# Layer-1 linear attention and butterfly stage: two pipelines, or one joint pipeline

### What does this kernel compute?

```python
...
h = layernorm(x) * scale_a + shift_a
q, k, v = h @ W_Q, h @ W_K, h @ W_V           # 16 heads x 8
q, k = softmax(q, channels of a head), softmax(k, over heads)
o = per token: q (k^T v)                      # 8 x 8 sums for each token
x1 = x + gate_a * o
h = layernorm(x1) * scale_f + shift_f
g = gelu(butterfly(h @ W_exp) + bias)         # 128 -> 512, composed into one matrix, wu
y = butterfly(g) @ W_con + bias               # 512 -> 128, composed into one matrix, wd
out = x1 + gate_f * y
```

### What was edited?

The two pipelines become one (`pe_joint`, `act_joint`, `dve_joint`, `pool_joint`). Step n works on linear group n and on the butterfly of group n - 3 (its normalisation, `IN_LAG`) and n - 4 (its matmuls, `UP_LAG`); all steps are written out, with no hardware loop. The semaphores of the normalisation are counted in the order of the joint sequence (`lpos`, `bpos`). Banks 4 and 5 hold the logits and the butterfly's hidden tiles in turn, bank 3 the butterfly's output and its turned form in turn, bank 2 alone the values. TensorE turns `XB` and `X1` where they lie; the staging copies go. The butterfly's centring moves from VectorE to ScalarE. The products of the linear stage are cut into halves. The diff, cut to its core (the bodies of stages that only moved are left out):

```diff
-        lin = [ctx.enter_context(nc.semaphore(f"s_lin{n}")) for n in range(2)]
...
+        UP_LAG, IN_LAG = 4, 3
+
+        def lpos(m):
+            return Q0 + m + max(0, m - IN_LAG)
+
+        def bpos(m):
+            return Q0 + m + min(m + IN_LAG + 1, GROUPS)
...
+            def turn(m, par):
+                pe.wait_ge(s.x_in, m + 1)
+                pe.wait_ge(s.g_x, lpos(m))
+                for i in range(4):
+                    x = pe.transpose(PS[:, BANK_T, i * P:(i + 1) * P], XB[:, gtok(m) + i * P:gtok(m) + (i + 1) * P], ident[:, :])
+                x.then_inc(s.g_tp, 1)
...
+            def queries_keys(m, par):
...
+                pe.wait_ge(s.g_h, lpos(m) + 1)
                 within(pe, s.c_sub, 0, m * 2)
-                within(pe, s.c_v, 0, m - 1)
-                within(pe, s.c_kv, 0, (m - 1) * BY_POOL)
+                within(pe, s.d_g, 0, (m - UP_LAG + 1) * 4)
...
+            def values(m, par):
+                within(pe, s.c_v, 0, m)
+                within(pe, s.c_kv, 0, m * BY_POOL)
...
+            def up(m, par):
...
+                pe.wait_ge(s.c_sub, min(m + UP_LAG, GROUPS) * 2)
+                pe.wait_ge(s.g_h, bpos(m) + 1)
+                for j in range(4):
+                    within(pe, s.d_g, 0, m * 4 + (j - 1))
+                    pe.matmul(PS[:, 4 + j % 2, :], wu[:, j * P:(j + 1) * P], HFB[:, par, :], start=True, stop=True).then_inc(s.d_up, 1)
+
+            def down(m, par):
+                within(pe, s.d_g, 0, m * 4 + 4)
+                within(pe, s.d_o, 0, m)
+                for j in range(4):
+                    x = pe.matmul(PS[:, 3, :], wd[:, j, :], GD[:, par, j, :], start=(j == 0), stop=(j == 3))
+                x.then_inc(s.d_dn, 1)
...
+        def pe_joint(pe):
...
+            stages = ((0, down_weights, "mid"), (UP_LAG + 1, turn_out), (UP_LAG, up), (2, summed(2)), (2, summed(3)),
+                      (0, lambda m, p: pe_turn_back(pe, lpos(m), 0, p), "mid"), (IN_LAG, turn_x1), (UP_LAG, down), (0, queries_keys, "late"),
+                      (0, values, "late"), (1, summed(0), "late"), (1, summed(1), "late"), (IN_LAG, lambda m, p: pe_turn_back(pe, bpos(m), 0, p)), (-1, turn, "late"))
+            return Pipeline(pe, GROUPS, stages, GROUPS + UP_LAG + 1, 0, 2)
...
+        def act_joint(act):
...
+            stages = ((0, down_weights, "early"), (1, values, "early"), (1, exponentials, "early"), (UP_LAG + 1, outputs), (UP_LAG, gelus), (0, lambda m, p: act_center(act, lpos(m)), "early"),
+                      (0, scaled, "mid"), (IN_LAG, lambda m, p: act_center(act, bpos(m))), (IN_LAG, scaled_x1))
...
+        def dve_joint(dve):
...
+            stages = ((1, maxima, "early"), (0, lambda m, p: dve_stats(dve, lpos(m), 0, p), "early"), (1, sums, "early"), (1, products(0), "early"), (2, residual, "early"),
+                      (IN_LAG, lambda m, p: dve_stats(dve, bpos(m), 0, p)), (1, products(1), "early"), (UP_LAG, gated))
...
+            stages = ((0, lambda m, p: pool_shifts(pool, lpos(m)), "early"), (1, keys, "early"), (1, queries(0), "early"), (IN_LAG, lambda m, p: pool_shifts(pool, bpos(m))), (1, queries(1), "early"))
+            return Pipeline(pool, GROUPS, stages, GROUPS + UP_LAG + 1, 0, 2)
...
-            for m in range(GROUPS):
-                sp.wait_ge(s.x_in, m + 1)
-                sp.wait_ge(s.g_tp, DEPTH * GROUPS + m - 1)
-                sp.dma_start(HSG[:, m % 2, :], XB[:, gtok(m):gtok(m) + BANK]).then_inc(lin[m % 2], 16)
```

More of the change, by code:

```diff
@@ L105 @@
 m_gps m_g m_hid m_o m_res
-x_in c_qkv c_v c_red c_sub c_e c_qn c_kv c_kvp c_t0 c_t c_qt c_o c_x3 wt_ps wt
+x_in c_qkv c_vps c_v c_red c_sub c_e c_qn c_kv c_kvp c_t0 c_t c_qt c_o c_x3 wt_ps wt
 d_up d_g d_dn d_y d_x4 d_ot d_o
@@ L1265, in spread @@
             return v[:, :, 0:H1].unsqueeze(3).to_broadcast([P, 4, H1, HD1]), v[:, :, H1:].unsqueeze(3).to_broadcast([P, 4, HD1, H1])
+        cut5, cut6 = Cut(cut4.at), Cut(HSG_AT + 4 * BANK)
+        GD = cut5(2, 4, BANK)
+        assert cut5.at <= HSG_AT
+        HFB, XF, OB, YD = cut6(2, BANK), cut6(2, BANK), cut6(2, 4, P), cut6(BANK)
+        UP_LAG, IN_LAG = 4, 3
[3 more added lines that the diff above has]
+            return Q0 + m + min(m + IN_LAG + 1, GROUPS)
         def pe_linear(pe):
             def down_weights(m, par):
-                if once(m, 1):
+                if m == 1:
                     pe.wait_ge(s.bd_y, STAGES)
@@ L1274, in down_weights @@
                     x.then_inc(s.wd_ps, 1)
-            def qkv(m, par):
-                if once(m, 0):
+            def turn(m, par):
[5 more added lines that the diff above has]
+            def queries_keys(m, par):
+                if m == 0:
                     pe.wait_ge(s.m_hid, DEPTH * GROUPS * NH)
-                within(pe, s.g_h, Q0, m + 1)
+                pe.wait_ge(s.g_h, lpos(m) + 1)
                 within(pe, s.c_sub, 0, m * 2)
-                within(pe, s.c_v, 0, m - 1)
-                within(pe, s.c_kv, 0, (m - 1) * BY_POOL)
+                within(pe, s.d_g, 0, (m - UP_LAG + 1) * 4)
                 for i in range(4):
-                    x = HFG[:, par, i * P:(i + 1) * P]
-                    pe.matmul(PS[:, 4 + i // 2, i % 2 * 2 * D:(i % 2 + 1) * 2 * D], x, wqkvT[:, 0:2 * D], start=True, stop=True)
-                    x = pe.matmul(PS[:, 2 + par, i * D:(i + 1) * D], x, wqkvT[:, 2 * D:3 * D], start=True, stop=True)
+                    x = pe.matmul(PS[:, 4 + i // 2, i % 2 * 2 * D:(i % 2 + 1) * 2 * D], HFG[:, par, i * P:(i + 1) * P], wqkvT[:, 0:2 * D], start=True, stop=True)
                 x.then_inc(s.c_qkv, 1)
-            def taken(m, par):
-                within(pe, lin[par], 0, ((m >> 1) + 1) * 16)
+            def values(m, par):
+                within(pe, s.c_v, 0, m)
+                within(pe, s.c_kv, 0, m * BY_POOL)
+                for i in range(4):
+                    x = pe.matmul(PS[:, 2, i * D:(i + 1) * D], HFG[:, par, i * P:(i + 1) * P], wqkvT[:, 2 * D:3 * D], start=True, stop=True)
+                x.then_inc(s.c_vps, 1)
             def summed(i):
                 def f(m, par):
-                    if once(m, 0):
+                    if m == 0:
                         pe.wait_ge(s.wd, 2)
@@ L1301, in summed, with pe_butterfly, turn, turn_out @@
                 return f
-            return Pipeline(pe, GROUPS, ((0, down_weights, "mid"), (0, lambda m, p: pe_turn_back(pe, Q0, m, p), "mid"), (0, qkv, "late"), (1, summed(0), "late"), (1, summed(1), "late"),
-                                         (-1, lambda m, p: pe_turn(pe, Q0, m, p, taken), "late"), (1, summed(2), "late"), (1, summed(3), "late")), 3, 2, 2)
+            return down_weights, turn, queries_keys, values, summed
+        def pe_butterfly(pe):
+            def turn(m, par):
+                pe.wait_ge(s.c_x3, m + 1)
+                pe.wait_ge(s.g_x, bpos(m))
+                for i in range(4):
+                    x = pe.transpose(PS[:, BANK_T, i * P:(i + 1) * P], X1[:, m * BANK + i * P:m * BANK + (i + 1) * P], ident[:, :])
+                x.then_inc(s.g_tp, 1)
+            def up(m, par):
+                if m == 0:
+                    pe.wait_ge(s.wd, 2)
+                pe.wait_ge(s.c_sub, min(m + UP_LAG, GROUPS) * 2)
[9 more added lines that the diff above has]
+                x.then_inc(s.d_dn, 1)
+            def turn_out(m, par):
+                within(pe, s.d_x4, 0, m + 1)
+                for i in range(4):
+                    x = pe.transpose(PS[:, 3, i * P:(i + 1) * P], XF[:, par, i * P:(i + 1) * P], ident[:, :])
+                x.then_inc(s.d_ot, 1)
+            return turn, up, down, turn_out
@@ new lines, in pe_joint @@
+        def pe_joint(pe):
+            down_weights, turn, queries_keys, values, summed = pe_linear(pe)
+            turn_x1, up, down, turn_out = pe_butterfly(pe)
+            stages = ((0, down_weights, "mid"), (UP_LAG + 1, turn_out), (UP_LAG, up), (2, summed(2)), (2, summed(3)),
+                      (0, lambda m, p: pe_turn_back(pe, lpos(m), 0, p), "mid"), (IN_LAG, turn_x1), (UP_LAG, down), (0, queries_keys, "late"),
+                      (0, values, "late"), (1, summed(0), "late"), (1, summed(1), "late"), (IN_LAG, lambda m, p: pe_turn_back(pe, bpos(m), 0, p)), (-1, turn, "late"))
+            return Pipeline(pe, GROUPS, stages, GROUPS + UP_LAG + 1, 0, 2)
@@ L1306, in act_linear @@
         def act_linear(act):
             def scaled(m, par):
[L1308 to L1319, removed]
+                act.wait_ge(s.g_tb, lpos(m) + 1)
@@ L1321, in exponentials @@
+                within(act, s.c_vps, 0, m - 1)
+                act.activation(HFG[:, par, :], PS[:, BANK_TB, :], ACT.Identity, bias=modc[:, 1, 0, m // 2:m // 2 + 1], scale=modc[:, 1, 1, m // 2:m // 2 + 1]).then_inc(s.g_h, 1)
             def exponentials(m, par):
-                within(act, s.c_qkv, 0, m + 1)
-                within(act, s.c_kvp, 0, m - 1)
-                act.activation(VT[:, par, :], PS[:, 2 + par, BY_POOL * D:], ACT.Copy).then_inc(s.c_v, 1)
```

(138 more changed lines are left out.)

### Where does the old version spend its time?

How to read it: one execution, slowest core, us unless ns; L and a number is a source line. 1 busy time by engine, 2 the same in 40 slices (tenths; PEclk the granted TensorE clock), 3 DMA queues, 4 the chain that set the end, 5 groups by cost and what they waited for, 6 DMA issues and landing times.

```text
span 1077.6 us, 22711 instructions
## 1 busy us (share of the span) xinstructions
PE 931.7 (86%) x7813; PEld 629.1 (58%) x7813; DVE 767.1 (71%) x1599; ACT 580.8 (54%) x1323; POOL 557.4 (52%) x364
## 2 busy tenths in 40 slices
PE   4964899999999988997999999999789855666797
PEld 3742577777777764444777777777544444554443
DVE  6955577888888734556777888888467599995742
ACT  4534677777777742334777777777523322223242
POOL 0310455555555544865555555555568378775410
PEclk9985899999999988997999999999999978788999
DMA  8001211111111102212211111111111100000011
GB/s 246 3 1 29 64 40 40 38 37 37 43 42 38 32 21 81 70 38 72 51 40 38 37 37 37 37 40 41 40 40 59 60 10 20 10 0 0 11 30 39
DMA packets 40469, 44.41 MB, mean 41 GB/s; under 512 B 12179, under 2 KB 27486, under 8 KB 40030
## 3 DMA queue, kind: packets, MB, share of 16 engines
q1 hardware_dynamic: 38140, 43.46, 14.9%
q10 hardware_dynamic: 2274, 0.26, 0.2%
HBM read 18.27 MB, written 2.10 MB: 19 GB/s over the span
## 4 chain that ended last, share of the span: by engine, by line
PE 65%; DVE 15%; issue 8%; POOL 7%; ACT 3%; DMA 1%; DVEq 0%; ACTq 0%; POOLq 0%; SPq 0%
PE PS L784 6%; PE PS L837 6%; PE PS L816 6%; PE PS L789 5%; PE PS L798 5%; PE PS L824 5%; PE PS L851 5%; PE PS L785 5%; PE PS L1047 3%; PE PS L1048 3%; PE PS L1057 3%; PE PS L845 3%; POOL arena L1409 2%; DVE PS L1376 2%; PE PS L1443 2%
## 5 line engine op out<-in xcount | busy, mean ns | idle before, releaser
L971 POOL TENSOR_TENSOR arena<-arena,ropes 128x1024 f32<-128x1024 f32 x64 | 151.9, 2373 | 277.6 <-DVE arena L950 270.1
L977 POOL TENSOR_TENSOR arena<-arena 128x1024 f32<-128x1024 f32 x64 | 151.1, 2360 | 5.0
L923 DVE TENSOR_REDUCE floor<-arena 128x16 f32<-128x1024 f32 x64 | 78.1, 1220 | 86.9 <-ACT arena L879 86.9
L898 ACT ACTIVATE arena<-PS,mxs 128x128 f32<-128x128 f32 x512 | 139.0, 391 | 0.4 <-DVE mxs L961 0.4
L879 ACT ACTIVATE arena<-PS 128x1024 f32<-128x1024 f32 x64 | 65.8, 1029 | 79.8 <-PE PS L785 79.8
L1022 POOL TENSOR_TENSOR rsg<-mvg,mhalf 128x4 f32<-128x4 f32 x32 | 32.5, 1014 | 116.7 <-DVE mvg L1018 116.0
L961 DVE TENSOR_REDUCE mxs<-PS 128x8 f32<-128x1024 f32 x64 | 78.4, 1224 | 16.4 <-PE PS L816 12.6
L851 PEld LDWEIGHTS PS<-arena,wo 128*128 128x128 f32 x512 | 68.5, 196 | 32.7 <-issue 28.7
L950 DVE TENSOR_TENSOR arena<-arena,ropes 128x1024 f32<-128x1024 f32 x64 | 78.4, 1225 | 11.4 <-DVE arena L941 10.7
L1087 ACT ACTIVATE arena<-PS,b1c 128x512 f32<-128x512 f32 (+1 forms) x48 | 32.8, 687 | 95.4 <-PE PS L1048 95.4
L784 PE MATMUL PS<-wqkv,arena 128*128 128x512 f32 x128 | 73.6, 658 | 12.1 <-DVE arena L941 12.1
(11 more groups left out here) (213 smaller groups left out, 1941.2 us busy)
## 6 DMA issues: line engine op xcount, KB each, us to landing
arena<-arena SPq DMA_DIRECT2D x128, 130.0 KB, 2.3
arena<-in_L_ffn_up_weights SPq DMA_DIRECT2D x9, 512.0 KB, 3.6
arena<-in_L_ffn_down_weights SPq DMA_DIRECT2D x9, 512.0 KB, 3.6
arena<-XA SPq DMA_DIRECT2D x128, 32.0 KB, 1.9
arena<-in_L_attn_x SPq DMA_DIRECT2D x2, 1024.0 KB, 6.8
arena<-XB SPq DMA_DIRECT2D x8, 256.0 KB, 2.3
out_x<-arena SPq DMA_DIRECT2D x8, 256.0 KB, 2.3
wqkv<-in_L_ffn_wqkv SPq DMA_DIRECT2D x2, 768.0 KB, 4.5
```

What stands on the lines that cost most here:

```text
L898: x = act.activation(EX[:, par % 2, k, :], PS[:, 4 + k // PAIRS, (k % PAIRS) * P:(k % PAIRS + 1) * P], ACT.Exp, bias=mxs[:, k:k + 1])
L971: pool.tensor_tensor(QS, QN[:, par % 2], tab, ALU.mult).then_inc(s.qk_s, 1)
L977: pool.tensor_tensor(QR.rearrange(halves, x=2), QC.rearrange(halves, x=2), QS.rearrange(halves, x=2)[:, :, ::-1, :], ALU.add).then_inc(s.q ...
```

### What were the times without the change?

| what | before |
|---|---|
| time, median of 3 runs | 1080.01 us |
| profiled execution: time, span | 1079.39 us, 1077.6 us |
| mean granted TensorE clock | 0.941 |
| TensorE busy | 931.7 us (86%) |
| VectorE busy | 767.1 us (71%) |
| ScalarE busy | 580.8 us (54%) |
| GpSimd busy | 557.4 us (52%) |
| chain that ended last | PE 65%, DVE 15%, issue 8%, POOL 7% |

### What did the forecast say?

VectorE was taken to bound joint steps (18.0 us plus 2 of waits); 49 + 80 + 18 + 32 + 8 = 187 us from the first linear matmul at 856.2 ends the span near 1043, time about 1046 us, range 1030 to 1066.

### Faster or slower?

New time over old: 0.9733, so faster.

The joint kernel takes 1048.37 us (median of 3 runs, 1048.2 to 1051.59) against 1080.01 us before: ratio 0.9733, 95% interval 0.968 to 0.9785. The profiled execution took 1051.59 us, its span is 1049.8 us, the mean granted TensorE clock 0.95.

What follows compares the result with a forecast made beforehand.

Steps and rivals of the forecast that it cites:

- the joint step: One linear and one butterfly group passing together: 20 us, from 18.0 us of VectorE work plus 2 us of waits.
- the count of steps: Whole stage: three linear steps, four joint, one in which the linear part runs out, three of butterfly alone, then output.
- 18.0 of VectorE's work: VectorE in one joint step: 15.5 us linear plus 4.1 butterfly, less 1.6 of centring moved to ScalarE.
- the 2 us of waits: Allowance added to VectorE's 18.0 us of work in each joint step, making 20 us.
- Four fully joint steps: Middle of the stage: the butterfly lags four steps, so only four of eight groups overlap fully, 80 us.
- three linear steps before them: Start of the stage: three linear steps of 16.45 us each, 49 us.
- The end: After the full joint steps: 18 us while the linear part runs out, 32 for butterfly alone, 8 for output.
- 10.5 us for a butterfly group alone: Last three butterfly groups: some 10.5 us each, against 9.2 before, the chain being short of cover; 32 us together.
- TensorE was forecast at 17.3 us of a step: TensorE in one joint step at full clock: 8.8 us linear plus 8.5 butterfly, 17.3 us.
- ScalarE was forecast at 8.7 us of work: ScalarE in one joint step: about 3.2 + 3.9 + 1.6 = 8.7 us, not a limit.
- The strongest way to the other side: Joint stage: shared banks and in-order queues prevent overlap, five steps cost 25.7 us each; no chance of its own given.
- The 1082 us named for it: Whole kernel without overlap: five steps of 25.7 us plus longer fill and drain, time ending near 1082 us.

### Why was the prediction right?

The kernel became 2.7% faster, from 1080.01 to 1048.37 us, because the work of butterfly groups now runs beside that of linear groups, mostly on TensorE and ScalarE while VectorE is the full engine. The number that shows it: with nothing changed in the joint code but the butterfly's lag, so that no group overlaps, the kernel took 1090.43 us. There a linear group takes 15.87 us and a butterfly group 10.80; in a joint step both pass in 20.03. The rest of the change did not carry the gain: the two old stages with steps written out took 1074.84 us, and with the staging copies removed as well 1079.24 us.

The prediction of 1046 us was right in its mechanism and in its main terms, the joint step and the count of steps. The good fit of the whole is in part luck: an allowance without a row behind it, and errors in the last groups that cancelled.

- The joint step was forecast at 20 us, 18.0 of VectorE's work and 2 of waits. It lasted 20.03 us. VectorE was busy 19.3 of it, of which 1.3 us is one addition held up while GpSimd multiplied (2.03 us, alone 0.69). Its own work is thus 18.0, as forecast. The Trainium skill, page "Perfetto Trace Analysis", section "Optimization Strategy", says that a kernel with several regimes can gain from interleaving them; the runs agree, 26.67 us apart against 20.03 together.
- What the 2 us of waits would be was not said, and no row gave their size; that they fit is luck. They are 1.3 us of this hold and 0.7 us in which VectorE was idle. That the hold stands between VectorE and GpSimd, and is not VectorE's load alone, was shown twice. With 1.36 us of centring added to VectorE three of four steps stayed within 0.01 us of the joint kernel's; the fourth, at a granted clock of 0.85, took 22.13. With the addition reading one operand from PSUM it took 0.69 us, and three of four steps fell by 1.0 to 1.4 us, all four from 80.5 to 77.5 us together. The time, 1047.76 us, did not fall by anything that the runs resolve.
- Four fully joint steps were forecast, 80 us, and three linear steps before them, 49 us: 129 together. From the first linear reduction to the last it was 130.05.
- The end was forecast at 18 us for the step in which the linear part runs out, 32 for three butterfly groups alone and 8 of output, 58 in all, and took 59.3. Its parts fit less well. The butterfly's first products started at 993.13, 1011.19, 1024.84 and 1035.64 us, and the end came at 1049.8: 2.7 us of lead, then 18.1, 13.7, 10.8, and 14.2 for the last group with the output. The first of the three took 3 us more than the 10.5 forecast, since it waited for its normalisation behind the last linear group's residual (1017.71 us); the last one with the output took 4 us less than 10.5 + 8. The forecast of 10.5 us for a butterfly group alone, longer than the 9.2 before, was right in kind: once nothing linear is left it is 10.80. In the joint order the turn of a group's output waits for VectorE's gating, and stands ahead of the next first product in TensorE's queue.
- What the forecast left out: the first linear matmuls take some 1.8 us until VectorE can begin. GpSimd was not added up either; it was busy 15.0 us of a joint step, less than VectorE.
- TensorE was forecast at 17.3 us of a step at the full clock and was busy 16.0 at a granted clock of 1.00. That the clock would be full was assumed, not read from a row.
- ScalarE was forecast at 8.7 us of work in a step and had 11.3. The difference is two table loads of 1.28 us, since exponentials and Gelus alternate. They did not lie on the chain of the joint step, though they came onto it when VectorE's addition was made shorter.
- The strongest way to the other side, shared banks and in-order queues that keep the groups apart at 25.7 us a step, did not occur: the two banks that logits and hidden tiles share were handed over inside the step. The 1082 us named for it do not follow from its terms: 49 + 5 x 25.7 + 32 + 8 us from 856.2 on give a span of 1073 us and a time of some 1076, and the fill and drain behind the rest were not worked out. With the groups kept apart by a longer lag the kernel took 1090.43 us.
- The staging copies were left uncounted, and rightly: in the two old stages with steps written out, removing them took the stretch from the first linear matmul to the end from 219.2 to 218.0 us, and the time did not fall.

### What carries over to other kernels?

When two stages have different limiting engines, a joint step can be costed by adding each engine's work and taking the largest sum, plus the waits, which here were a guess until the joint trace showed them. Count only the steps in which both really run: here four of eight, and each further step of lag cost 8.7 us from four to six steps (17.3 / 2) and 6.5 from six to ten (26.0 / 4). Before work is moved off the fullest engine, look whether its busy time hides a hold: 1.36 us of centring put back on VectorE cost nothing that the times resolve (1051.09 us against 1048.37).

### What did the runs show of the hardware that was not expected?

A VectorE addition with both operands in SBUF (128 x 512, f32) took 2.03 us beside a GpSimd multiplication and 0.69 us alone; with one operand in PSUM it took 0.69 us beside the same multiplication. The Trainium skill, page "SBUF — State Buffer", section "Who interferes with whom", says that a VectorE instruction with two SBUF inputs contends with a GpSimd instruction that reads SBUF; the runs agree. Such a hold counts as busy time in the profile, so an engine that shows 19.3 of 20 us can still take 1.36 us more.

A small VectorE instruction of the normalisation (128 x 4, in place in SBUF) took 0.17 to 0.24 us in the joint steps of the changed kernel. In three other runs it once came up while a GpSimd product of 128 x 1024 ran, and ended with that product: it took 2.06 us with a lag of six, 1.24 with the gated product in PSUM and 0.78 with the centring on VectorE. With the lag of six that is 1.8 of the 2.1 us by which one joint step was longer than the changed kernel's. Why this one is held, no run tests.

TensorE's granted clock rose from 0.81 over 20 us of the linear stage before to 1.00 in the last three joint steps, where TensorE was busy 16.0 of 20.03 us, not 13.24 of 20. What that was worth depends on the level. With the centring on VectorE two steps at 0.91 took 20.03 and 20.04 us, as at 1.00, since VectorE and GpSimd set the step; and with a lag of ten, linear steps alone took 15.86 us at 0.89 and 15.87 at 0.78. One joint step at 0.85 took 22.13: there VectorE waited 0.96 us for TensorE's sums and 0.41 for a turn behind them.
